# A fused attention and mixture-of-experts kernel: copies between POOL's powers, the fifth chunk's placement, the point of the result loads, and the last group in halves

## The edit

It does five things. The number of POOL's copies between its powers becomes six in place of five or six (eight before the last power). The fifth chunk's first half is picked in step 7, and its rest, its rank and its placement come in tiles 2 to 5 in place of 2 to 8; group 7's norm and gate, the second table, and the sixth chunk come two to three tiles later. In steps 5 to 7 VectorE's small dependent operations for the table stand between other operations, and half of the fourth chunk is picked a step earlier. The load-back of results stands at the load of tile 66 in place of 63, and `combine` starts at u = 60 in place of 55, with two and from u = 66 three additions for each tile. The last group is loaded, added and stored in two halves, on VectorE alone.

```diff
-EARLY = 63
+EARLY = 66
@@ SyncE
+            def load_half(h):
+                n = K * (GB * GC + 2 * h)
+                sp.dma_start(yb[:, GC, 2 * K * h:2 * K * (h + 1)], ev[:, n:n + 2 * K, :]).then_inc(s_yb[GC + h], 16)
...
             wait_stores(T)
-            load_y(GC)
+            load_half(0)
+            load_half(1)
             sp.wait_ge(s_f, GC)
             store_out(GF, GC)
-            sp.wait_ge(s_f, NG)
-            sp.wait_ge(s_sum, 1)
-            store_out(GC, NG)
-            sp.wait_ge(s_out, 16 * 4)
+            for h in range(2):
+                sp.wait_ge(s_f, GC + 1 + h)
+                sp.dma_start(ov[:, GB * GC + 2 * h:GB * GC + 2 * h + 2, :],
+                             xs[:, GB * GC + 2 * h:GB * GC + 2 * h + 2, :]).then_inc(s_out, 16)
+            sp.wait_ge(s_out, 16 * 5)
@@ POOL
             scatter(0, 4, 8)
-            scatter(1, 0, 1)
+            scatter(1, 0, 2)
             rstd2(3)
-            scatter(1, 1, 7)
+            scatter(1, 2, 8)
             rstd2(4)
-            scatter(1, 7, 8)
-            scatter(2, 0, 4)
+            scatter(2, 0, 6)
             rstd2(5)
-            scatter(2, 4, 8)
-            scatter(3, 0, 2)
+            scatter(2, 6, 8)
+            scatter(3, 0, 4)
             rstd2(6)
-            scatter(3, 2, 8)
+            scatter(3, 4, 12)
             rstd2(7)
-            scatter(3, 8, 16)
+            scatter(3, 12, 16)
...
-            add_parts(GC)
@@ VectorE, step
                 for b in range(GB):
+                    if st == 5:
+                        plan_a(b)
                     ins = v.scalar_tensor_tensor(al[:, b, :], ...)
-                if st == 5:
-                    plan_a()
-                    for i in range(4):
-                        table_op(1, i)
                 if g1 >= 0:
                     add_x1(g1)
                     stats2(g1)        # for group 4 now with table_op(1, 0..8) between its operations
-                if st + 1 in RANKS:
+                if st == 5:
+                    table_op(1, 9)
+                    pick(3, 0, GB)
+                    find(3, 0, GB)
+                elif st + 1 in RANKS:
                     c = RANKS[st + 1]
-                    pick(c)
-                    find(c)
+                    b0 = GB if c == 3 else 0
+                    pick(c, b0)
+                    find(c, b0)
                     mark(c)
-                if st == 5:
-                    for i in range(4, 10):
-                        table_op(1, i)
+                if st == 7:
+                    pick(4, 0, GB)
+                    find(4, 0, GB)
@@ VectorE, tiles
                 elif u == 2:
-                    pick(4)
+                    pick(4, GB)
+                    find(4, GB)
                 elif u == 3:
+                    mark(4)
+                elif u == 5:
+                    place(4)
+                elif u == 6:
                     norm2(NG - 1)
-                elif u == 4:
-                    find(4)
-                elif u == 5:
-                    mark(4)
-                elif u == 6:
+                elif u == 7:        # table_op(2, ..) u 6, 7 -> 7, 8; plan_c 11 -> 9; spread 12 -> 11
...
-                elif u == 8:
-                    place(4)
-                elif u == 9:
+                elif u == 12:
                     pick(5)
                     find(5)
...
-                elif u == 14:
+                elif u == 16:
                     place(5)
...
-                elif u >= CB_FROM and done < GF * GB * K:      # CB_FROM = 55
-                    for _ in range(2):
+                elif u >= 60:
+                    for _ in range(2 if u < 66 else 3):
                         combine(done)
                         done += 1
...
-            dve.wait_ge(s_yb[GC], 16)
-            for b in [*range(DB, GB), *range(DB)]:
-                add_y(GC, 0, b).then_inc(s_f1, 1)
-            for b in range(DB):
-                dve.wait_ge(s_f1, GB * NG - DB + b + 1)
-                ins = add_y(GC, 1, b)
-            ins.then_inc(s_f, 1)
+            for h in range(2):
+                dve.wait_ge(s_yb[GC + h], 16)
+                for b in (2 * h, 2 * h + 1):
+                    add_y(GC, 0, b).then_inc(s_f1, 1)
+                for b in (2 * h, 2 * h + 1):
+                    dve.wait_ge(s_f1, GB * GC + b + 1)
+                    ins = add_y(GC, 1, b)
+                ins.then_inc(s_f, 1)
@@ TensorE, tiles
+                elif u == 4:
+                    rank(4)
-                elif u == 5:
+                elif u == 8:
                     gate_tokens(NG - 1)
-                elif u == 7:
+                elif u == 10:
                     gate(NG - 1)
-                    rank(4)
...
```

More of the change, by code:

```diff
@@ L60 @@
 HALF = (P / 2 - 0.5) / P
-DB = 2
 def build(nc, x, ctx_in, pt, lens, w_a, w_c, w_gate, w_in, b_in, w_out, b_out, out):
@@ L120, in build @@
         ex, al, alT = sb("ex", [P, GB, P]), sb("al", [P, GB, P]), sb("alT", [P, GB, P])
-        part, xmT = sb("part", [P, GB, P]), sb("xmT", [P, GB, P])
+        xmT = sb("xmT", [P, GB, P])
         rows = sb("rows", [P, NB, ROW])
@@ L161, in build @@
         s_yst = [sem(f"s_yst{a}") for a in range(UY)]
-        s_yb = [sem(f"s_yb{g}") for g in range(NG)]
+        s_yb = [sem(f"s_yb{g}") for g in range(NG + 1)]
         s_out = sem("s_out")
@@ L176, in build @@
         t_down, t_y, t_dst = (sem("t_" + n) for n in "down y dst".split())
-        s_f, s_f1, s_ft, s_sum = sem("s_f"), sem("s_f1"), sem("s_ft"), sem("s_sum")
+        s_f, s_f1 = sem("s_f"), sem("s_f1")
         RANKS = {3: 0, 4: 1, 5: 2, 7: 3}
@@ L412, in store_y @@
                                      bounds_check=NROWS - 1, oob_is_err=False).then_inc(s_yst[a], 16)
[L414 to L418, removed]
             rstd1(0, 1)
@@ L570, in _ @@
                     logit_copy(NG - 2)
-                elif t == 5:
+                elif t == 8:
                     token_copy(NG - 1)
-                elif t == 7:
+                elif t == 10:
                     logit_copy(NG - 1)
@@ L577, in _ @@
                     sc.activation(th[:, :], md[:, :], ACT.Tanh, scale=-0.5).then_inc(s_th, 1)
[L579 to L584, removed]
         @block.vector
@@ L605, in window, with stats @@
                 v.tensor_tensor(mask[:, :], above[:, :], below[:, :], ALU.min).then_inc(s_mask, 1)
-            def stats(g, st, mv, ve, s_st, s_mv, s_ve):
+            def stats(g, st, mv, ve, s_st, s_mv, s_ve, table=False):
                 for b in range(GB):
+                    if table:
+                        table_op(1, b)
                     ins = v.bn_stats(st[:, g % 2, b, :], xs[:, GB * g + b, :])
                 ins.then_inc(s_st, 1)
+                if table:
+                    table_op(1, GB)
                 dve.wait_ge(s_st, g + 1)
@@ L613, in stats @@
                     ins = v.bn_aggr(mv[:, b, :], st[:, g % 2, b, :])
-                ins.then_inc(s_mv, 1)
+                    if b == GB - 1:
+                        ins.then_inc(s_mv, 1)
+                    if table:
+                        table_op(1, GB + 1 + b)
                 dve.wait_ge(s_mv, g + 1)
@@ L623, in stats2 @@
                 dve.wait_ge(q["x1"], g + 1)
-                stats(g, st2, mv2[:, g % 2], ve2[:, g % 2], q["st2"], q["mv2"], q["ve2"])
+                stats(g, st2, mv2[:, g % 2], ve2[:, g % 2], q["st2"], q["mv2"], q["ve2"], table=g == 4)
             def shift1(g):
@@ L696, in link, with chain @@
                 dve.wait_ge(s_r, links[0])
+            def chain(ins):
+                links[0] += 1
+                ins.then_inc(s_r, 1)
             def pick(c, b0=0, b1=2 * GB):
                 lo, hi = CHUNKS[c]
-                dve.wait_ge(q["logc"], hi)
+                dve.wait_ge(q["logc"], min(hi, lo + b1 // GB))
                 for b in range(b0, min(b1, (hi - lo) * GB)):
@@ L744, in _, with plan_a @@
             placed = []
[L746 to L749, removed]
+            def plan_a(i):
+                dve.wait_ge(s_r, links[0])
+                if i == 0:
+                    dve.wait_ge(s_rkc, len(placed))
+                    chain(v.tensor_tensor(seen[:, :], base[:, :], ecap[:, :], ALU.subtract))
+                elif i == 1:
+                    chain(v.tensor_scalar(scaled[:, :], seen[:, :], 1.0 / P, -HALF, ALU.mult, ALU.add))
+                elif i == 2:
+                    chain(v.tensor_scalar(num[:, 0, :], scaled[:, :], ROUND, -ROUND, ALU.add, ALU.add))
+                else:
+                    chain(v.tensor_tensor(first[:, 1, :], etile[:, :], num[:, 0, :], ALU.add))
             def plan_b():
@@ L778, in table_op @@
                 if i == 0:
-                    link(v.tensor_tensor_scan(ends[:, 0:w], ones40[:, 0:w], nk, 0.0, ALU.mult, ALU.add))
+                    chain(v.tensor_tensor_scan(ends[:, 0:w], ones40[:, 0:w], nk, 0.0, ALU.mult, ALU.add))
                 elif i == 1:
```

(62 more changed lines are left out.)

## What the kernel has to compute

```python
    # cross attention: encoder = ctx, decoder = layernorm(x), window of +-16 around p_t, gaussian weight
    score = jnp.einsum('nqh,hk,nlk->nql', decoder_h_t, W_a, encoder_outputs)
    score = jnp.where(mask[:, None, :], -1000000000.0, score)
    align = jax.nn.softmax(score, axis=2) * gauss[:, None, :]
    context = jnp.einsum('nql,nlh->nqh', align, encoder_outputs)
    x = x + jnp.tanh(jnp.concatenate([context, decoder_h_t], axis=2) @ W_c.T)
    # experts, on layernorm(x): D = 128, D_MLP = 512, E = 8, K = 2
    gate_logits = jnp.einsum('bpd,de->bpe', xn, W_gate)
    top_w, top_idx = jax.lax.top_k(gate_logits, K)
    top_w = jax.nn.softmax(top_w, axis=-1)
    combine = jnp.einsum('bpke,bpk->bpe', jax.nn.one_hot(top_idx, E), top_w)
    for e in range(E):
        h = jax.nn.gelu(xn @ W_in[e] + b_in[e], approximate=False)
        out = out + combine[..., e, None] * (h @ W_out[e] + b_out[e])
    x = x + out
```

## The kernel as it stood

| | before |
|---|---|
| device time, median of 3 runs | 260.55 us (260.09 to 262.36) |
| profiled execution, its own time | 259.89 us |
| its span in the profile | 258.1 us |
| PE busy | 216.2 us (84%) |
| POOL busy | 161.0 us (62%) |
| DVE busy | 161.1 us (62%) |
| POOL's copies into the table, L404 | 63.2 us, 64 of 988 ns |
| POOL's stores of results, L411 | 70.2 us, 71 of 989 ns |
| share of the ending chain: PE / DVE / DMA | 66% / 11% / 7% |

### Its profile

How to read it: one execution, slowest core, us unless ns; L and a number is a source line. 1 busy time by engine, 2 the same in 40 slices (tenths; PEclk the granted TensorE clock), 3 DMA queues, 4 the chain that set the end, 5 groups by cost and what they waited for, 6 DMA issues and landing times.

```text
span 258.1 us, 7324 instructions
## 1 busy us (share of the span) xinstructions
PE 216.2 (84%) x1771; PEld 202.2 (78%) x1771; DVE 161.1 (62%) x731; ACT 152.8 (59%) x526; POOL 161.0 (62%) x189
## 2 busy tenths in 40 slices
PE   6768989999788899999999999999999089997000
PEld 5547867777668789999999999999999089997000
DVE  3758898788697487776754445454442067767630
ACT  2867967977645656566766766767667226763010
POOL 6537536765767757377777777777777754556110
PEclk9997999999999999999999999999999959999555
DMA  5683835875212432114443433232221493055550
GB/s 169 159 243 118 225 118 183 278 215 166 79 43 65 126 89 74 33 55 119 126 121 116 114 102 92 85 93 87 79 77 56 144 357 114 22 143 178 117 168 0
DMA packets 36808, 31.94 MB, mean 124 GB/s; under 512 B 4561, under 2 KB 31507, under 8 KB 36768
## 3 DMA queue, kind: packets, MB, share of 16 engines
q1 hardware_dynamic: 32448, 22.95, 32.1%
q0 software_dynamic: 4320, 8.53, 9.6%
HBM read 20.22 MB, written 11.70 MB: 124 GB/s over the span
## 4 chain that ended last, share of the span: by engine, by line
PE 66%; DVE 11%; DMA 7%; ACT 5%; issue 3%; POOL 2%; SPq 2%; DVEq 1%; ACTq 0%; POOLq 0%
PE bank L1098 24%; PE bank L1086 23%; DMA yb<-eout 3%; PE bank L1079 3%; PE bank L992 3%; DVE al L666 2%; DMA xs<-in_x 2%; PE bank L934 2%; DMA eout<-ys,dst 2%; PE bank L993 2%; PE bank L1013 2%; PE bank L945 2%; DVE st L609 2%; POOL eout L411 2%; ACT alT L470 1%
## 5 line engine op out<-in xcount | busy, mean ns | idle before, releaser
L554 ACT ACTIVATE hid<-bank,binT 128x128 f32<-128x128 f32 x284 | 81.2, 368 | 53.4 <-PE bank L1086 53.4
L411 POOL DMA_INDIRECT eout<-ys,dst x71 | 70.2, 989 | 31.3 <-issue 14.6
L1098 PE MATMUL bank<-wo,hid 128*128 x568 | 76.9, 280 | 6.7 <-DVE ys L826 6.7
L404 POOL DMA_INDIRECT slots<-rows,slot x64 | 63.2, 988 | 24.6 <-issue 17.4
L1098 PEld LDWEIGHTS bank<-wo,hid 128*128 128x128 f32 x568 | 70.4, 195 | 7.4 <-issue 7.2
L1086 PE MATMUL bank<-xT,wi_t 128*128 128x128 f32 x568 | 76.0, 278 | 0.0
L1086 PEld LDWEIGHTS bank<-xT,wi_t 128*128 128x128 f32 x568 | 70.0, 194 | 0.0
L811 DVE COPY wi_t<-wi 128x512 f32 x71 | 31.2, 439 | 19.0 <-issue 15.8
L826 DVE TENSOR_TENSOR ys<-bank,boutb 128x128 f32<-128x128 f32 x71 | 20.6, 291 | 33.1 <-PE bank L1098 30.3
L838 DVE SCALAR_TENSOR_TENSOR xs<-yb,wt,xs 128x128 f32<-128x128 f32 x62 | 18.4, 351 | 13.1 <-DMA yb<-eout 13.1
L544 ACT ACTIVATE xT<-bank 128x128 f32<-128x128 f32 x71 | 20.8, 293 | 1.6 <-PE bank L1079 1.6
(11 more groups left out here) (139 smaller groups left out, 272.2 us busy)
## 6 DMA issues: line engine op xcount, KB each, us to landing
xin<-slots SPq DMA_DIRECT2D x71, 66.0 KB
yb<-eout SPq DMA_DIRECT2D x8, 512.0 KB, 4.9
xs<-in_x SPq DMA_DIRECT2D x8, 256.0 KB, 3.2
enc<-in_ctx SPq DMA_DIRECT2D x8, 256.0 KB, 4.6
gs<-gauss_d SPq DMA_DIRECT2D x8, 256.0 KB, 4.9
wi<-in_w_in SPq DMA_DIRECT2D x4, 512.0 KB, 6.2
wo<-in_w_out SPq DMA_DIRECT2D x4, 512.0 KB, 7.4
eout<-ys,dst POOLq DMA_INDIRECT x71, 2.4
```

What stands on the lines that cost most here:

```text
L404: g.indirect_dma_start(slots, bass.IndirectOffsetOnAxis(ap=slot[:, n, j:j + 1], axis=0), rows[:, n, :], None).then_inc(s_scat[c], 16)
L411: g.indirect_dma_start(eout, bass.IndirectOffsetOnAxis(ap=dst[a][:, :], axis=0), ys[a][:, :], None, bounds_check=NROWS - 1, oob_is_err=Fal ...
L554: ins = sc.activation(hid[t % 3][:, c, :], p_H[t % 2][:, c * P:(c + 1) * P], ACT.Gelu, bias=binT[:, bass.ds(ev * MC + c, 1)])
L1098: ins = mm(p_Y(t), hid[t % 3][:, c, :], wo[:, bass.ds(ev * M + c * P, P)], start=c == 0, stop=c == MC - 1)
```

## Timing with the edit

The edit saved 6.7% of the run time.

The changed kernel takes 243.45 us (median of 4 runs, 241.78 to 244.38) against 260.32 us of the kernel before in the same comparison (259.77 to 262.36): ratio 0.9331, 95% interval 0.9259 to 0.9404. The profiled execution took 243.72 us with a span of 242.0 us, 16.1 us less than before.

What follows compares the result with a forecast made beforehand. From the tiles on PE was taken to set the pace, one tile in 1.90 us, with one break at u = 55. Gains of 9.3 + 0.8 + 0.4 = 10.5 us led to 250.0 us, range 247.0 to 253.5.

Steps and rivals of the forecast that it cites:

- the break in the tiles: At u = 55 VectorE idles 9.08 us for loaded results and PE runs dry; combine at u = 60 gains 9.3 us.
- behind the last store: Last group in halves: the first part is added and stored while the second arrives, gaining 0.5 to 1 us.
- the early stages: Steps 5 and 6 to tile 4: 1.5 us from hidden small operations, about 1 taken back, 0.4 us in the sum.
- POOL's earlier start: Fifth chunk's copies start about 6 us sooner, so the 48th store lands near 196 and the load starts near 197.
- 4 us to spare: At u = 60 the results are in by 202, while VectorE asks for them near 206.5.
- The step that failed: Kernel's end: the 10 us after POOL's addition at 248.00 were read as mostly the store; 0.5 to 1 us gained.
- small operations hidden in steps 5 and 6: Steps 5 and 6, before the tiles: hiding these operations may give 1.5 us.
- the half chunk ahead of the first weight copies: Before the first tile: together with the rank in tile 4 it takes back about 1 us.
- the rank in tile 4: Early tiles: together with the half chunk ahead of the first weight copies it takes back about 1 us.

## Review

### Why the prediction was right in direction and too small by over a third

The prediction was 250.0 us with a range of 247.0 to 253.5; the kernel takes 243.45 us, 16.9 us less than before. It summed three gains to 10.5 us: 9.3 us from the break in the tiles, 0.8 us behind the last store, 0.4 us from the early stages. What made the kernel faster is that VectorE asks for the first results five tiles later, which gave 8.9 us, and that POOL has no addition left behind its last store, which gave 6.4 us at the end of the program.

**The break in the tiles was right.** In the kernel before, at u = 55, VectorE idled 9.08 us for results whose load had gone out at 202.30, and that stopped the weight copies and TensorE. With the demand moved to u = 60 the bias of tile 57 comes at 205.83 in place of 214.74, 8.9 us sooner, where 9.3 was forecast. The kernel before with the later demand alone took 251.72 us against 260.16.

**What was wrong in it was the need for POOL's earlier start.** The forecast let POOL's stores come 6 us sooner, the load start near 197, and saw 4 us to spare. The stores began 4.5 us sooner (134.23 in place of 138.77), but the load went out only 2.7 us sooner, at 199.63: it left 4.7 us after the 48th store had begun, where it was 2.7 us before, and why stays open. The gain doesn't hang on it. With the later demand alone VectorE found the results there without a wait, though their load had left only 4.3 us ahead, so the earlier copies add slack and no time: the changed kernel with the whole reordering ahead of the stores undone takes 244.24 us, and its interval overlaps that of the change.

**The step that failed is the end.** The forecast read the 10 us between POOL's last addition and the end as mostly the output's store, and allowed 0.5 to 1 us for the halves. The store was issued at 248.93 and SyncE had it landed at 251.4, so it took 2.5 of the 10 us. The rest, from 251.4 to 258.1, was the program waiting for POOL's drain, which lasts until 9.2 us after POOL's last work: 248.76 to 258.0 before the change, 231.41 to 240.6 after it. The change takes POOL's addition away, so POOL's last work is its last store, and the drain runs while the last group is loaded and added. From POOL's last store to the end it is 11.9 us in place of 19.1: 7.2 us gained where 0.8 was forecast. In the traces that is 6.4 us more than the sum allowed, while the break and the start of the first tile gave together 0.8 us less; the medians lie 16.9 us apart and the two traces 16.1.

That it is the drain, and not the halves, was shown from both sides. One instruction of 0.09 us on POOL, put behind the last addition of the changed kernel, took the time to 250.85 us, with the output stored at 242.0 and the end at 249.4. The kernel before with the shares of POOL and ScalarE moved to VectorE, and no halves, took 253.39 us against 260.16. That kernel needs 12.7 us from POOL's last store to the end, the one before 19.1 and the changed one 11.9, so the halves, which were not tried by themselves, are left with some 0.8 us, as forecast.

The Trainium skill, on the page VectorE: DVE Perf Modes, section "The DRAIN you can't avoid", gives some 12 ns, constant, on all five engines, for the DRAINs that the runtime's preamble and postamble bring along. No row here tells whether the drains at the end of this kernel's block are of that kind, and the figure doesn't carry over to them: SyncE's took 7 ns, but POOL's took 9,245 to 11,275 ns in the six traces (of the two kernels and of four between them), and it ended the program in three.

**The early stages were about right, and the start of the first tile hides it.** The forecast let the small operations hidden in steps 5 and 6 give 1.5 us, and the half chunk ahead of the first weight copies and the rank in tile 4 take back about 1. The first tile starts at 84.57 us, where it started at 84.64 before, but the executions differ already ahead of these edits: in the six traces step 2 opens between 27.31 and 30.31 us. Each step opens with ScalarE's copy of the transposed attention weights; in ScalarE's timeline that of step 5 and that of step 7, first of the kernel before, then of the changed one:

```profile
56.60 0.60 ACT L470 ACTIVATE alT<-bank 128x512 f32<-128x512 f32 x1 [0.26 <-PE bank L945]
...
76.27 0.60 ACT L470 ACTIVATE alT<-bank 128x512 f32<-128x512 f32 x1 [2.00 <-PE bank L945]
```

```profile
57.02 0.60 ACT L468 ACTIVATE alT<-bank 128x512 f32<-128x512 f32 x1 [0.26 <-PE bank L959]
...
75.03 0.60 ACT L468 ACTIVATE alT<-bank 128x512 f32<-128x512 f32 x1 [1.52 <-PE bank L959]
```

The two steps take 18.0 us in place of 19.7, and so they do in all six traces: 18.0 in the two with the new order, 19.7 in the four with the old. But VectorE then picks half of the fifth chunk ahead of the first weight copies, and TensorE waits for these; TensorE's timeline of the changed kernel:

```profile
83.20 0.30 PE L1093 MATMUL bank<-ident,xin 128*128 128x128 f32 x1 [0.46 <-ACT xT L542]
84.57 1.13 PE L1100 MATMUL bank<-xT,wi_t 128*128 128x128 f32 x8 [1.06 <-DVE wi_t L826]
```

From the opening of step 7 to the first tile it is 9.5 us with the new order and 8.4 to 8.8 with the old. From there to the bias of tile 57, in the four traces without the break, it is 121.3 us with the new order and 120.8 with the old. Over those four 1.7 us are gained and 1.2 to 1.5 given back, which leaves 0.1 to 0.5 us, and the times can't tell that from nothing. That the half chunk and the rank are what costs this was read from the traces and not tried by itself.

### What to carry to other kernels

When the last stretch of a kernel looks longer than its last store, read the instructions that end the program: here the output was stored 6.7 us before the end, and one engine's drain filled the gap. An engine whose ending is slow should get its last work early; the shares of POOL and ScalarE in the last sum made VectorE's part of it 2.13 us in place of 2.19, and POOL's addition cost 6.4 us at the end. And where an engine that feeds others runs in order, moving the point at which it asks for late data can be worth more than making the data come sooner: five tiles later removed the whole wait and gave 8.4 us, while stores that began 4.5 us sooner added only slack.

### What the runs showed of the hardware

In all six traces POOL's drain at the end of the program ends 9.1 to 9.2 us after POOL's last instruction, whatever that is: an addition (248.76 to 258.0), a scattered store (231.41 to 240.6) or the clearing of one number (240.14 to 249.3). Ahead of the clearing POOL had issued no DMA for 8 us, so the landing of its last store isn't what takes the time; what POOL does in it, and whether it hangs together with the 135 scattered DMAs that it issued before, stays open. VectorE's drains took 528 to 1,053 ns and ended within some 0.1 us of its last addition; ScalarE's took 669 to 816 ns.
